# Row tiles in the front and attention products, a weight half prepared later, and a spare gather on GpSimd

## The chip, the cores and the metric

The program runs on all 8 cores of one Trainium2 chip. Each core handles one of 8 sequences, and the cores don't talk to each other. The metric is the device time of one execution in microseconds (us), that of the slowest core; several executions are timed and their median is given. The engines of a core are TensorE (PE in the profile, its weight loads PEld), VectorE (DVE), ScalarE (ACT), GpSimd (POOL) and the queue of SyncE (SP), which issues DMA transfers. They run side by side and wait for each other by semaphores.

## The reference

For each sequence of 512 tokens with 192 channels:

```python
h = weight[x]                                        # rows of an 8000 x 192 table
a = _layernorm(h)                                    # residual stream of the attention layer
n = _ln(a, ln1_w, ln1_b)
k, v, sr = n @ Wk_a.T, n @ Wv_a.T, sigmoid(n @ Wr_a.T)
y = bi_wkv(decay / T, first / T, k, v)               # forward and backward recurrence over tokens
a = a + sr * y @ Wo_a.T
n = _ln(a, ln2_w, ln2_b)
kf = square(relu(n @ Wk_f.T))
a = a + sigmoid(n @ Wr_f.T) * (kf @ Wv_f.T)
h = h + a
h = h + gelu(_layernorm(h) @ in_weight.T + in_bias) @ out_weight
```

`bi_wkv` keeps, in each direction, a weighted sum of values, the sum of the weights and a running maximum of the exponents:

```python
mm = jnp.maximum(m + w, kt)
e1, e2 = jnp.exp(m + w - mm), jnp.exp(kt - mm)
a, b, m = e1 * a + e2 * vt, e1 * b + e2, mm
```

## The kernel before

Everything is unrolled by hand: each engine has one list of instructions in the order of the code, and there is no scheduler. The 512 tokens are four tiles of 128 (j = 0 to 3). The 192 channels are split into a tall part of 128 channels and a low part of 64. After the transposes channels lie on partitions and tokens along the row.

**The front.** SyncE issues ids, small vectors, the attention weights and an identity. VectorE turns ids into row numbers. GpSimd issues four indirect gathers, one for each tile, into `h0` (L319 to L324). VectorE takes mean and variance of each tile (`stats`, `mean_var`) and writes two arguments for each tile into `var_arg` (L550): row 0 for the plain layer norm that gives the residual, row 1 for the two layer norms in a row that give the input of the attention. GpSimd raises them to the power -1/2 (`first_inv_sqrt`, L265) for tiles 0 and 1 together, then tile 2, then tile 3, both rows at once. VectorE scales (`normalise_token`, L567, into `normed`) and makes the residuals of tiles 0 and 1 (`first_residual`, L573).

**TensorE in the front.** TensorE runs a train of 21 products on a zero tile (`still`, L977, `keep_warm`). It then transposes tile after tile (`turn_tokens`, L896 to L902): the tall channels (L900) and the low ones (L901) into PSUM. ScalarE, and VectorE for one piece, move them with scale and shift into `x_a` (tall) and `x_b` (low), half of the sequence (256 tokens) at a time. Then come the keys: a tall product (`keys_a_tall`, L908, weights of 128 rows) and a low one (`keys_a_low`, L918, weights of 64 rows) for each half. All these products are float32; one of them shows as two records in the trace. Behind them stand the values, the keys in scan order for the packed 64-channel slot, and the receptances, 512 columns each (L923 to L931).

**The recurrence.** Three slots (F, G, S) go through VectorE: a running maximum of the keys by a scan (`first_maxima_f`, L633, in two halves for slot F, the second half right behind its keys), distances (L648), then scans of sums (L654). ScalarE takes exponentials (`decay_factors`, L400), GpSimd multiplies, TensorE adds products by the identity (L960).

**Weights of the channel mix.** `kf_w` holds each of two parts of Wk_f as a high part (ScalarE, L370, `high_part`) and the rest (GpSimd, L287, `low_part`). SyncE issues their transfers once the last gather has landed (L247 to L249). ScalarE makes both high parts ahead of the first decay factors (L473 to L475), GpSimd both rests ahead of the first weighed values. The weight halves of `in_w` are split in the same way, with their rests on GpSimd on either side of the first squares.

**Attention output.** `attention_first_half` (L985) multiplies the gated values of tiles 0 and 1 by `wo_w`: both tiles with `zB` (L991), then both with `zA` (L994); VectorE takes statistics of each tile in PSUM (L543). `weigh_state_g` (L687) is VectorE's part of the product of state and weight for slot G. From the first channel-mix products on (`first_chunks`, L1018) TensorE works nearly without a pause to the end.

Of the kernel before, what the change touches and what calls it, by code (L numbers as in the profile page):

```python
# [14 lines left out]
P = 128  # L15
# [9 lines left out]
def tower(nc, ids_in_dram, table, vecs_in_dram, ident_in_dram, w_qkv, w_qkv_b, w_wo, w_kf, w_rf, w_vf, w_in, w_out, w_ln2, out):  # L25
# [13 lines left out]
    TOKENS = ["tiles01", "tile2", "tile3"]  # L39
# [9 lines left out]
    POOL_PRODUCTS = ["A_centre", "F_den", "F_num", "G_den", "S_centre", "G_num0"]  # L49
    DVE_PRODUCTS = ["S_den", "S_num", "G_num1"]  # L50
# [13 lines left out]
    with ExitStack() as ctx:  # L64
# [3 lines left out]
        def sem(name):  # L68
            return ctx.enter_context(nc.semaphore(name))
# [24 lines left out]
        rows = sb("rows", [P, NT], U32)  # L94
        h0 = sb("h0", [P, NT, C])
# [34 lines left out]
        turned_a, turned_b = (ps[:, 0], ps[:, 6]), (ps[:, 1], ps[:, 7])  # L130
# [16 lines left out]
        stored = sem("stored")  # L147
# [114 lines left out]
        def _(pool):  # L262
            g = nc.gpsimd

            def first_inv_sqrt(event):  # L265

                h, cols = ((0, slice(0, 2)), (1, slice(0, 1)), (1, slice(1, 2)))[TOKENS.index(event)]
                pool.wait_ge(var_ready, nth(VARIANCES, event))
                g.tensor_tensor(rstd[:, h, :, cols], var_arg[:, h, :, cols], minus_half[:, :, cols], ALU.pow)\
                    .then_inc(rstd_ready, 1)  # L270
# [45 lines left out]

            g.memset(minus_half[:], -0.5).then_inc(pool_step, 1)
# [41 lines left out]
        def _(act):  # L359
# [888 lines left out]
```

## Time and profile before

| | us |
|---|---|
| median of 3 runs | 77.32 |
| lowest and highest | 76.85, 77.47 |
| the profiled execution | 76.87 |
| its span on the slowest core | 75.0 |
| its spans on cores 1, 2 and 7 | 75.0, 74.9, 75.0 |
| its spans on the other cores | 74.6 to 74.8 |
| PE busy in the span | 67.6 (90%) |
| DVE busy | 50.8 (68%) |
| ACT busy | 41.9 (56%) |
| POOL busy | 38.4 (51%) |

A span runs from the first to the last instruction of a core; the profiled execution's time is 1.87 us more than the longest span. The trace holds every core, and the engines' shares above are those of core 7. The granted TensorE clock is 1.0 or 0.999 on every core.

### The profile page before, as it was taken

The numbers are of one execution on the slowest core, as the hardware profiler recorded it, in microseconds if no ns is written. First come the engines' busy times: TensorE is split into PE (matmuls) and PEld (weight loads), VectorE is DVE, ScalarE is ACT, GpSimd is POOL, SyncE is SP. The second block draws the span as 40 slices with busy tenths as digits, with TensorE's granted clock in tenths as the row PEclk, the third lists the DMA queues.
The fourth block names the chain that finished last, engine by engine and source line by source line (L and its number), as shares of the span: only waits on it lengthen the run. The fifth ranks groups of instructions, "written<-read, shape, count | busy, mean of one in ns | idle before, by whom it ended". The sixth has DMA issues, their size and how long they took to land.

```text
span 75.0 us, 1131 instructions; the slowest of 8 cores (74.6 to 75.0 us)
## 1 busy us (share of the span) xinstructions
PE 67.6 (90%) x365; PEld 54.2 (72%) x365; DVE 50.8 (68%) x147; ACT 41.9 (56%) x82; POOL 38.4 (51%) x43
## 2 busy tenths in 40 slices
PE   0299999999998699999989999999999999999960
PEld 0277884444442446779669999999979989999950
DVE  3530696789999998978987642445539635999720
ACT  6001008839999999999667796400840873680000
POOL 1088774078899999641395969940300259000000
PEclk9999999999999999999999999999999999999999
DMA  0385008989994000000000000000000000100021
GB/s 1 32 164 188 15 14 234 247 174 325 305 303 191 5 0 0 0 0 0 9 0 0 4 0 0 9 0 0 0 0 0 0 4 0 52 0 9 21 84 52
DMA packets 2582, 4.58 MB, mean 61 GB/s; under 512 B 634, under 2 KB 1608, under 8 KB 2576
## 3 DMA queue, kind: packets, MB, share of 16 engines
q1 hardware_dynamic: 2384, 4.40, 21.8%
q0 software_dynamic: 192, 0.10, 0.6%
q8 instruction: 3, 0.05, 0.3%
q14 instruction: 3, 0.02, 0.1%
HBM read 4.40 MB, written 0.39 MB: 64 GB/s over the span
## 4 chain that ended last, share of the span: by engine, by line
PE 55%; DMA 13%; ACT 8%; POOL 8%; issue 6%; DVE 5%; SPq 0%; POOLq 0%; DVEq 0%
PE ps L1060 13%; PE ps L960 9%; DMA raw_kf<-in_w_kf 8%; PE ps L954 3%; PE ps L951 3%; PE ps L957 3%; PE ps L952 3%; PE ps L956 3%; DMA h<-in_table,rows 3%; POOL h L321 3%; PE ps L1089 3%; PE ps L1027 3%; DMA ids<-in_ids 2%; PE ps L943 2%; POOL st_den L303 2%
## 5 line engine op out<-in xcount | busy, mean ns | idle before, releaser
L977 PE MATMUL ps<-still 128*128 128x512 f32 x27 | 10.2, 526 | 3.4 <-DVE still L801 3.4
L977 PEld LDWEIGHTS ps<-still 128*128 128x128 f32 x27 | 6.6, 256 | 5.0 <-DVE still L801 3.4
L276 POOL TENSOR_TENSOR ln_rstd<-ln_arg,minus_half 128x2 f32<-128x2 f32 x4 | 2.9, 727 | 12.2 <-DVE ln_arg L564 12.2
L457 ACT ACTIVATE hid<-ps,vecs 128x256 f32<-128x256 f32 x12 | 5.7, 476 | 4.7 <-PE ps L957 3.5
L1060 PE MATMUL ps<-vf_w,hid 128*128 128x192 f32 x48 | 8.3, 326 | 0.0
L1060 PEld LDWEIGHTS ps<-vf_w,hid 128*128 128x128 f32 x48 | 7.7, 190 | 0.0
L321 POOL DMA_INDIRECT h<-in_table,rows x4 | 4.2, 1058 | 3.8 <-issue 3.8
L315 POOL TENSOR_TENSOR hid<-hid 128x256 f32<-128x256 f32 x9 | 5.3, 615 | 0.6 <-ACT hid L455 0.6
L287 POOL TENSOR_TENSOR kf_w<-raw_kf,kf_w 128x768 fp32r<-128x768 f32 x2 | 3.6, 1816 | 3.5 <-ACT kf_w L370 3.5
L455 ACT ACTIVATE hid<-ps 128x256 f32<-128x256 f32 x12 | 4.3, 381 | 1.5 <-PE ps L957 1.0
L1060 PE MATMUL ps<-out_w,hid 128*128 128x192 f32 x24 | 4.2, 326 | 0.0
L287 POOL TENSOR_TENSOR in_w<-raw_in,in_w 128x768 fp32r<-128x768 f32 x2 | 3.7, 1842 | 0.6 <-DVE normed L598 0.6
L1060 PEld LDWEIGHTS ps<-out_w,hid 128*128 128x128 f32 x24 | 3.9, 190 | 0.0
L654 DVE TENSOR_TENSOR_SCAN st_num<-ps,ev 128x511 f32<-128x511 f32 x3 | 3.6, 1202 | 0.3 <-POOL ev L298 0.3
L785 DVE TENSOR_TENSOR hid_split<-hid,hid_split 128x128 fp32r<-128x128 f32 x12 | 3.5, 292 | 0.4
L543 DVE BATCH_NORM_STATS2 stats<-h 128x6 f32<-128x192 f32 x4 | 1.3, 356 | 3.5 <-DMA h<-in_table,rows 3.5
L654 DVE TENSOR_TENSOR_SCAN st_den<-ps,new_in 128x511 f32<-128x511 f32 x3 | 3.6, 1212 | 0.0
L951 PE MATMUL ps<-act_a,in_w 128*128 128x256 f32 x12 | 3.6, 303 | 0.0
L450 ACT ACTIVATE gate<-ps 128x384 f32<-128x384 f32 x2 | 1.0, 491 | 4.7 <-PE ps L1052 4.6
L745 DVE TENSOR_TENSOR hid<-hid,ps 128x256 f32<-128x256 f32 x3 | 1.3, 421 | 3.3 <-ACT hid L455 3.3
L1089 PE MATMUL ps<-out_split,hid_split 128*128 128x384 f32 x12 | 3.5, 355 | 0.0
L954 PE MATMUL ps<-act_a,in_w 128*128 128x256 f32 x12 | 3.4, 282 | 0.0
(185 smaller groups left out, 207.7 us busy)
## 6 DMA issues: line engine op xcount, KB each, us to landing
raw_kf<-in_w_kf SPq DMA_DIRECT2D x2, 384.0 KB, 4.7
raw_in<-in_w_in SPq DMA_DIRECT2D x1, 768.0 KB, 9.0
vf_w<-in_w_vf SPq DMA_DIRECT2D x1, 576.0 KB, 10.5
out_w<-in_w_out SPq DMA_DIRECT2D x1, 576.0 KB, 12.4
qkv_w<-in_w_qkv SPq DMA_DIRECT2D x1, 416.0 KB
out<-resid SPq DMA_DIRECT2D x4, 96.0 KB, 1.6
wo_w<-in_w_wo SPq DMA_DIRECT2D x1, 288.0 KB, 6.8
raw_rf<-in_w_rf SPq DMA_DIRECT2D x1, 192.0 KB, 6.5
```

Of the source, the lines that this page charges most:

```text
L287: g.tensor_tensor(dst[:, 2 * part + 1, :], raw[:, part, :], dst[:, 2 * part, :].bitcast(F32), ALU.subtract).then_inc(low, 1)
L315: g.tensor_tensor(x, x, x, ALU.mult).then_inc(pool_squared, 1)
L321: g.indirect_dma_start(out=h0[:, j, :], out_offset=None, in_=table, in_offset=bass.IndirectOffsetOnAxis(ap=rows[:, j:j + 1], axis=0), boun ...
L455: a.activation(hid[:, m, half(h)], bank[:, 0:HT], ACT.Relu).then_inc(relu_ready, 1)
L457: a.activation(hid[:, m, half(h)], bank[:, 0:HT], ACT.Gelu, bias=vecs[:, B_IN + m:B_IN + m + 1])\
L654: v.tensor_tensor_scan(state[:, s, write][:, o], keep_bank[s][:, read][:, o], new[:, s, read][:, o], 0.0, ALU.mult, ALU.add).then_inc(st_r ...
L951: mm(o, w[:, 0, cols], act_a[:, 0, c], start=True, stop=False)
L954: mm(o, w[:, 0, cols], act_a[:, 1, c], start=False, stop=False)
L960: ins = mm(bank, lhs, rhs, start=first, stop=done is not None)
L977: mm(bank, still[:, 0:P], still[:], start=True, stop=True)
L1060: ins = mm(o, hid[:, m, j * P:(j + 1) * P], w[:, m, :], start=(m == 0), stop=(m == NH - 1))
L1089: ins = mm(bank, high, out_split[:, m, :, :], start=(m == 0), stop=(m == NH - 1))
```

## The change

GpSimd starts with a gather of 16 rows (`spare`, all of row 0) that nobody reads; it waits for its landing ahead of the first power. The powers for tiles 0 and 1, 2 and 3 cover only row 1 of `var_arg`; row 0 of all four tiles is a fourth event ("residuals"), with its variances written by VectorE behind the scaling of tile 2. Tiles 2 and 3 are transposed into banks of their own, moved by ScalarE and VectorE tile by tile, and their keys are taken in products of 128 columns. The residuals of tiles 0 and 1 stand between the two halves of slot F's maximum. The second part of `kf_w` is made behind the load of the gelu table on ScalarE, and on GpSimd behind the power of the first channel-mix norm; the first half of `in_w`'s rest moves behind the first squares. GpSimd takes over `weigh_state_g`. The first attention products go tile by tile.

```diff
-            for j in range(2):
-                mm(attention_bank(j), zB[:, j * P:(j + 1) * P], wo_w[:, 1, :], start=False, stop=False)
-            pe.wait_ge(z_ready, nth(GATED, "A0"))
-            for j in range(2):
-                mm(attention_bank(j), zA[:, j * P:(j + 1) * P], wo_w[:, 0, :], start=False, stop=True)
+            for j in range(2):
+                mm(attention_bank(j), zB[:, j * P:(j + 1) * P], wo_w[:, 1, :], start=False, stop=False)
+                pe.wait_ge(z_ready, nth(GATED, "A0"))
+                mm(attention_bank(j), zA[:, j * P:(j + 1) * P], wo_w[:, 0, :], start=False, stop=True)
...
+            g.memset(no_rows[:], 0).then_inc(pool_step, 1)
+            pool.wait_ge(pool_step, 1)
+            g.indirect_dma_start(out=spare[:], out_offset=None, in_=table,
+                                 in_offset=bass.IndirectOffsetOnAxis(ap=no_rows[:, 0:1], axis=0),
+                                 bounds_check=VOCAB - 1, oob_is_err=False).then_inc(spare_in, 16)
             g.memset(minus_half[:], -0.5).then_inc(pool_step, 1)
...
-            pool.wait_ge(pool_step, 1)
+            pool.wait_ge(pool_step, 2)
+            pool.wait_ge(spare_in, 16)
             first_inv_sqrt("tiles01")
             first_inv_sqrt("tile2")
             first_inv_sqrt("tile3")
+            first_inv_sqrt("residuals")
             low_part(kf_w, raw_kf, kf_high, kf_low, 0)
-            low_part(kf_w, raw_kf, kf_high, kf_low, 1)
             weigh_values(0)
...
             weigh_state(1, st_num, "G_num", half(0))
+            weigh_state(1, st_num, "G_num", half(1))
             low_part(rf_w, raw_rf, rf_high, rf_low, 0)
             low_part(rf_w, raw_rf, rf_high, rf_low, 1)
             inv_sqrt("mix0")
-            pool.wait_ge(normed_ready, nth(LN, "mix0"))
-            low_part(in_w, raw_in, in_high, in_low, 0)
+            low_part(kf_w, raw_kf, kf_high, kf_low, 1)
             inv_sqrt("mix1")
             square(0)
+            low_part(in_w, raw_in, in_high, in_low, 0)
             low_part(in_w, raw_in, in_high, in_low, 1)
             square(1)
...
-            affine(x_a[:, half(0)], turned_a[0][:, half(0)], slice(0, P), LN1_W).then_inc(xa_ready, 1)
-            affine(x_b[low, half(0)], turned_b[0][up, half(0)], up, LN1_W + 1).then_inc(xb_ready, 1)
-            affine(x_b[up, half_rev(0)], turned_b[0][up, half(0)], up, LN1_W + 1).then_inc(xr_ready, 1)
-            act.wait_ge(x_turned, 4)
-            affine(x_a[:, half(1)], turned_a[1][:, half(1)], slice(0, P), LN1_W).then_inc(xa_ready, 1)
-            act.wait_ge(x1_ready, 1)
-            affine(x_b[up, half_rev(1)], turned_b[1][up, half(1)], up, LN1_W + 1).then_inc(xr_ready, 1)
-            for part in range(2):
-                act.wait_ge(kf_in[part], 16)
-                high_part(kf_w, raw_kf, kf_high, part)
+            affine(x_a[:, half(0)], ps[:, 0, half(0)], slice(0, P), LN1_W).then_inc(xa_ready, 1)
+            affine(x_b[low, half(0)], ps[up, 1, half(0)], up, LN1_W + 1).then_inc(xb_ready, 1)
+            for j in (2, 3):
+                act.wait_ge(x_turned, j + 1)
+                affine(x_a[:, j * P:(j + 1) * P], turned_a[j], slice(0, P), LN1_W).then_inc(xa_ready, 1)
+            affine(x_b[up, half_rev(0)], ps[up, 1, half(0)], up, LN1_W + 1).then_inc(xr_ready, 1)
+            act.wait_ge(x1_ready, 2)
+            affine(x_b[up, half_rev(1)].rearrange("p (j t) -> p j t", j=2), ps[up, 4:6, 2 * P:3 * P],
+                   up, LN1_W + 1).then_inc(xr_ready, 1)
+            act.wait_ge(kf_in[0], 16)
+            high_part(kf_w, raw_kf, kf_high, 0)
             decay_factors(0)
...
             a.preload_act_table_set("gelu_and_others")
+            act.wait_ge(kf_in[1], 16)
+            high_part(kf_w, raw_kf, kf_high, 1)
             normalise_odd(0)
```

TensorE at the start of the program, where the names are those of the section on the kernel. Before:

```order
L900 MATMUL ps<-ident,normed 128x128
L901 MATMUL ps<-ident,normed 128x128
L918 MATMUL ps<-x_b,qkv_b 128x256
L908 MATMUL ps<-x_a,qkv_w 128x256
L918 MATMUL ps<-x_b,qkv_b 128x256
L928 MATMUL ps<-x_a,qkv_w 128x512
```

The same place of TensorE's list after the change, from the transposes of tile 3 (L911, L912) on:

```order
L911 MATMUL ps<-ident,normed 128x128
L912 MATMUL ps<-ident,normed 128x128
L929 MATMUL ps<-x_b,qkv_b 128x256
L919 MATMUL ps<-x_a,qkv_w 128x128
L929 MATMUL ps<-x_b,qkv_b 128x128
L919 MATMUL ps<-x_a,qkv_w 128x128
L929 MATMUL ps<-x_b,qkv_b 128x128
L939 MATMUL ps<-x_a,qkv_w 128x512
```

The low product of the first half stays; the tall and the low one of the second half are now two each, in turn.

VectorE from the last statistics of the front to the first distance. Before (L570 scales, L576 makes residuals, L633 is the maximum in halves):

```order
L570 TENSOR_SCALAR normed<-h,mean_var,rstd 128x192 x2
L581 SCALAR_TENSOR_TENSOR shift<-mean_var,rstd 128x2
L576 TENSOR_SCALAR resid<-h,mean_var,rstd 128x192 x2
L612 TENSOR_SCALAR x_b<-ps,vecs 64x256
L633 SCALAR_TENSOR_TENSOR mx<-wu,ps 128x256
L633 SCALAR_TENSOR_TENSOR mx<-wu,mx,ps 128x256
L648 SCALAR_TENSOR_TENSOR ps<-mx,wu,ps 128x512
```

VectorE at that place after the change:

```order
L586 TENSOR_SCALAR normed<-h,mean_var,rstd 128x192
L573 TENSOR_SCALAR var_arg<-mean_var 128x2x2
L586 TENSOR_SCALAR normed<-h,mean_var,rstd 128x192
L629 TENSOR_SCALAR x_b<-ps,vecs 64x128 x2
L650 SCALAR_TENSOR_TENSOR mx<-wu,ps 128x256
L592 TENSOR_SCALAR resid<-h,mean_var,rstd 128x192 x2
L598 SCALAR_TENSOR_TENSOR shift<-mean_var,rstd 128x2
L650 SCALAR_TENSOR_TENSOR mx<-wu,mx,ps 128x256
L665 SCALAR_TENSOR_TENSOR ps<-mx,wu,ps 128x512
```

The residuals and the shift moved from behind the last scaling to between the two halves of the maximum.

GpSimd from the end of the recurrence to the squares, before (L303 states, L287 rests of weights, L276 powers, L315 squares):

```order
L303 TENSOR_TENSOR st_num<-st_num,weight 128x256
L287 TENSOR_TENSOR rf_w<-raw_rf,rf_w 128x192 x2
L276 TENSOR_TENSOR ln_rstd<-ln_arg,minus_half 128x2
L287 TENSOR_TENSOR in_w<-raw_in,in_w 128x768
L276 TENSOR_TENSOR ln_rstd<-ln_arg,minus_half 128x2
L315 TENSOR_TENSOR hid<-hid 128x256 x6
L287 TENSOR_TENSOR in_w<-raw_in,in_w 128x768
```

GpSimd there after the change:

```order
L306 TENSOR_TENSOR st_num<-st_num,weight 128x256 x2
L290 TENSOR_TENSOR rf_w<-raw_rf,rf_w 128x192 x2
L279 TENSOR_TENSOR ln_rstd<-ln_arg,minus_half 128x2
L290 TENSOR_TENSOR kf_w<-raw_kf,kf_w 128x768
L279 TENSOR_TENSOR ln_rstd<-ln_arg,minus_half 128x2
L318 TENSOR_TENSOR hid<-hid 128x256 x6
L290 TENSOR_TENSOR in_w<-raw_in,in_w 128x768 x2
```

The rest of the second part of `kf_w` took the place of the first half of `in_w`, which went behind the squares.

## Rows read from the trace of the kernel before

**Rows 1.** The chain that ended last, core 7: start us, us, what.

```profile
3.77 4.31 DMA h<-in_table,rows
...
15.60 0.76 DVE mx L633
...
47.68 3.91 PE ps L1060 x24
...
72.59 0.36 DVE resid L789
```

**Rows 2.** Timeline of VectorE, core 2: start us, us, instruction [idle before <-releaser].

```profile
12.39 0.38 DVE L570 TENSOR_SCALAR normed<-h,mean_var,rstd 128x192 f32<-128x192 f32 x1 [0.59 <-POOL rstd L269]
...
12.75 0.66 DVE L576 TENSOR_SCALAR resid<-h,mean_var,rstd 128x192 f32<-128x192 f32 x2
...
15.40 0.75 DVE L633 TENSOR_TENSOR_SCAN mx<-wu,mx,ps 128x256 f32<-128x256 f32 x1 [0.68 <-PE ps L918]
...
72.38 0.36 DVE L789 TENSOR_TENSOR resid<-ps,resid 128x192 f32<-128x192 f32 x1 [1.20 <-PE ps L1060]
```

**Rows 3.** Timeline of VectorE and ScalarE, core 1.

```profile
15.19 0.75 DVE L633 TENSOR_TENSOR_SCAN mx<-wu,mx,ps 128x256 f32<-128x256 f32 x1 [0.55 <-PE ps L918]
...
16.66 0.84 ACT L370 ACTIVATE kf_w<-raw_kf 128x768 fp32r<-128x768 f32 x1 [1.28 <-DMA raw_kf<-in_w_kf]
...
72.56 0.36 DVE L789 TENSOR_TENSOR resid<-ps,resid 128x192 f32<-128x192 f32 x1 [1.20 <-PE ps L1060]
```

**Rows 4.** Timeline of TensorE, core 2.

```profile
3.35 7.83 PE L977 MATMUL ps<-still 128*128 128x512 f32 x21 [3.35 <-DVE still L801]
11.02 0.27 PE L900 MATMUL ps<-ident,normed 128*128 128x128 f32 x1
...
12.36 0.67 PE L908 MATMUL ps<-x_a,qkv_w 128*128 128x256 f32 x2
12.87 0.28 PE L900 MATMUL ps<-ident,normed 128*128 128x128 f32 x1
...
13.19 0.70 PE L918 MATMUL ps<-x_b,qkv_b 64*128 64x256 f32 x2
14.03 0.70 PE L908 MATMUL ps<-x_a,qkv_w 128*128 128x256 f32 x2
14.66 0.70 PE L918 MATMUL ps<-x_b,qkv_b 64*128 64x256 f32 x2
```

**Rows 5.** Timeline of ScalarE, core 2: the first tiles out of PSUM.

```profile
11.65 0.56 ACT L378 ACTIVATE x_a<-ps,vecs 128x256 f32<-128x256 f32 x1 [5.34 <-PE ps L901]
```

**Rows 6.** Timeline of TensorE behind the train, core 7.

```profile
10.96 0.30 PE L900 MATMUL ps<-ident,normed 128*128 128x128 f32 x1 [1.05 <-DVE normed L570]
```

**Rows 7.** Timeline of GpSimd and VectorE, core 7: row numbers, gathers, powers.

```profile
2.59 0.16 DVE L800 SCALAR_TENSOR_TENSOR rows<-ids,negative 128x4 uint32<-128x4 int32 x1
...
3.77 1.23 POOL L321 DMA_INDIRECT h<-in_table,rows  x1 [2.94 <-issue]
5.27 1.00 POOL L321 DMA_INDIRECT h<-in_table,rows  x1 [0.27 <-issue]
...
9.36 1.04 POOL L269 TENSOR_TENSOR rstd<-var_arg,minus_half 128x4 f32<-128x4 f32 x1 [0.56 <-DVE var_arg L556]
...
11.92 0.76 POOL L269 TENSOR_TENSOR rstd<-var_arg,minus_half 128x2 f32<-128x2 f32 x1 [0.78 <-DVE var_arg L556]
```

**Rows 8.** Timeline of TensorE's weight loads, core 7.

```profile
14.87 0.29 PEld L918 LDWEIGHTS ps<-x_b,qkv_b 64*128 64x128 f32 x2 [0.33 <-issue]
```

**Rows 9.** Timeline of three engines, core 7, where the weight's half goes.

```profile
37.05 0.46 ACT L385 ACTIVATE normed<-normed,ln_rstd 128x192 f32<-128x192 f32 x1 [0.92 <-DVE normed L589]
...
39.88 0.88 PE L1027 MATMUL ps<-act_b,kf_w 128*128 128x256 f32 x6
...
52.51 2.13 PE L1060 MATMUL ps<-vf_w,hid 128*128 128x192 f32 x12
```

**Rows 10.** Timeline of VectorE at the attention's output, core 7.

```profile
34.92 0.69 DVE L543 BATCH_NORM_STATS2 stats<-ps 128x6 f32<-128x192 f32 x2 [0.40 <-PE ps L994]
```

More of the change, by code:

```diff
@@ L38, in tower @@
     SLOTS = ["F", "G", "S"]
-    TOKENS = ["tiles01", "tile2", "tile3"]
+    TOKENS = ["tiles01", "tile2", "tile3", "residuals"]
     VARIANCES = TOKENS + LN
@@ L94, in tower @@
         rows = sb("rows", [P, NT], U32)
+        no_rows, spare = sb("no_rows", [16, 1], U32), sb("spare", [16, C])
         h0 = sb("h0", [P, NT, C])
@@ L129, in tower @@
         ps = ctx.enter_context(nc.psum_tensor("ps", [P, 8, T], F32))
-        turned_a, turned_b = (ps[:, 0], ps[:, 6]), (ps[:, 1], ps[:, 7])
+        turned_a = [ps[:, n, j * P:(j + 1) * P] for j, n in enumerate((0, 0, 6, 7))]
+        turned_b = [ps[:, n, m * P:(m + 1) * P] for m, n in ((0, 1), (1, 1), (2, 4), (2, 5))]
         key_a = ps[:].rearrange("p b t -> p (b t)")[:, 2 * T + HT:3 * T + HT]
@@ L265, in first_inv_sqrt @@
             def first_inv_sqrt(event):
-                h, cols = ((0, slice(0, 2)), (1, slice(0, 1)), (1, slice(1, 2)))[TOKENS.index(event)]
+                h, k, cols = ((0, 1, slice(0, 2)), (1, 1, slice(0, 1)), (1, 1, slice(1, 2)),
+                              (slice(0, 2), 0, slice(0, 2)))[TOKENS.index(event)]
+                power = minus_half[:] if event == "residuals" else minus_half[:, 0, cols]
                 pool.wait_ge(var_ready, nth(VARIANCES, event))
-                g.tensor_tensor(rstd[:, h, :, cols], var_arg[:, h, :, cols], minus_half[:, :, cols], ALU.pow)\
-                    .then_inc(rstd_ready, 1)
+                g.tensor_tensor(rstd[:, h, k, cols], var_arg[:, h, k, cols], power, ALU.pow).then_inc(rstd_ready, 1)
             def inv_sqrt(event):
@@ L573, in first_residual @@
             def first_residual(j):
-                dve.wait_ge(rstd_ready, nth(TOKENS, ("tiles01", "tiles01", "tile2", "tile3")[j]))
+                dve.wait_ge(rstd_ready, nth(TOKENS, "residuals"))
                 v.tensor_scalar(resid[:, j, :], h0[:, j, :], mean_var[:, 0, j, 0:1], rstd[:, j // 2, 0, j % 2:j % 2 + 1],
@@ L579, in last_shift @@
             def last_shift():
+                dve.wait_ge(rstd_ready, nth(TOKENS, "residuals"))
                 v.scalar_tensor_tensor(shift[:], mean_var[:, 0, 2:4, 0], -1.0, rstd[:, 1, 0, :], ALU.mult, ALU.mult)\
@@ L685, in weigh_state_s @@
                 v.tensor_tensor(state[:, 2, :], state[:, 2, :], s_weight, ALU.mult).then_inc(dve_prod_ready, 1)
-            def weigh_state_g(state, name, c):
-                dve.wait_ge(w_ready, nth(WEIGHTS, "G"))
-                dve.wait_ge(st_ready, nth(STATES, name))
-                v.tensor_tensor(state[:, 1, c], state[:, 1, c], weight[:, WEIGHTS.index("G"), c], ALU.mult)\
-                    .then_inc(dve_prod_ready, 1)
             def gain(name):
@@ L833, in _ @@
             low, up = slice(0, CB), slice(CB, P)
-            dve.wait_ge(x_turned, 4)
-            affine(x_b[low, half(1)], turned_b[1][up, half(1)], up, LN1_W + 1).then_inc(x1_ready, 1)
+            for j in (2, 3):
+                dve.wait_ge(x_turned, j + 1)
+                affine(x_b[low, j * P:(j + 1) * P], turned_b[j][up, :], up, LN1_W + 1).then_inc(x1_ready, 1)
             first_maxima_f(0)
+            first_residual(0)
+            first_residual(1)
+            last_shift()
             first_maxima_f(1)
@@ L858, in _ @@
             gate_values("A0")
-            weigh_state_g(st_num, "G_num", half(1))
             gain("A1")
@@ L1037, in first_chunks @@
                 pe.wait_ge(low_ready, 2)
+                pe.wait_ge(kf_low, 2)
                 for m in range(3):
@@ L1116, in _ @@
             keys_a_low(1)
+            keys_a_tall(2)
+            keys_a_low(2)
+            pe.wait_ge(xr_ready, 2)
             projection_a(value_a, VA)
             pe.wait_ge(pad_ready, 1)
-            pe.wait_ge(xr_ready, 2)
             projection_b(value_a, VA, value_filled)
@@ L1160, in _ @@
             keep_warm(ring_bank("kf0.0"), 2)
-            pe.wait_ge(kf_low, 2)
+            pe.wait_ge(kf_low, 1)
             first_chunks()
```

37 lines of the change are left out of this document (18 added, 19 removed).

## Prediction, made before the changed kernel was run

> **What bounds the kernel now.** I read the spans of all cores first, because the time is that of the slowest. Cores 1 and 7 take 75.0 us (the table of times), core 2 takes 74.9: three cores within 0.1 us. The chain of waits of core 7 is next [rows 1]: gather, layer norm, first keys, then the running maximum of the first scan slot at 15.60, and from there VectorE, the attention products and a TensorE that hardly pauses, up to the last sum, which starts at 72.59. The same two instructions on the other cores tell most. On core 2 the second half of that maximum starts at 15.40 and the last sum at 72.38, 56.98 apart [rows 2]; on core 7 15.60 and 72.59, 56.99 apart [rows 1]. So behind the maximum the program is a rigid block of 56.98 us, and the reader should ask of every core one thing: what makes the maximum start. Core 1 is the exception: 15.19 and 72.56, 57.37 apart [rows 3]. There ScalarE waited 1.28 us for the second part of the channel-mix weight, which it then split until 17.50, and only then began the decay factors. That delay costs core 1 57.37 - 56.98 = 0.39 us.
>
> Three different things thus set three cores: on core 7 a first gather that took 4.31 us from issue to landing [rows 1], on core 1 the late weight, on core 2 TensorE. On core 2 the train of 21 warming products runs from 3.35 to 11.18, the token transposes stand right behind it at 11.02, and ScalarE gets the first two tiles at 11.65 [rows 4, 5]. The transposes did not wait for the scaled tiles, so scaling those earlier can't start them earlier. On core 7 the same train ended at 9.92 and TensorE waited 1.05 us [rows 6]. The train's length differs by core because its products are slower for longer at the start on some (7.83 against 6.57 us for the same 21).
>
> **The change, part by part.**
>
> *Spare gather.* GpSimd's first gather takes 1.23 us, the next 1.00, and gathers follow each other after 0.27, while 3.77 - 2.76 = 1.01 us pass between the row numbers and the first one [rows 7]. Bounds for what the spare one takes off: nothing (a memset of VectorE ran beside the first gather and may be the cause of its length), and 1.01 - 0.27 + 0.23 = 0.97. I take 0.3, near the 0.23 of the row, because the wait for the rows stays. It can't delay the real ones: from about 0.8, 1.0 to begin, 1.23 long and 0.27 behind it give 3.3, ahead of 3.77.
>
> *Shorter power.* The residual's scale moves out of the first two tiles' power: 1.04 us for four columns against 0.76 for two [rows 7], so 0.28, and about 0.08 of VectorE for one small instruction less. With the 0.3 the last token would be scaled 0.36 to 0.74 earlier, at 12.0 to 12.4 rather than 12.77 (12.39 + 0.38) on core 2 [rows 2].
>
> *What TensorE makes of it.* On core 2 the transposes of tile 3 start at 12.87, right behind the first key product (12.36), which waited for ScalarE's first tile (11.65 + 0.56) and so for the train [rows 4, 5]. All of this stays. An earlier scaled token is worth 0.10 there at most, and I take 0.
>
> *Row tiles in the front.* The key products of the second half were one tall and one low of 256 columns; they become two and two of 128, alternating between weights of 128 rows and of 64. Rows on core 7 show what alternation costs: a weight load of 64 rows, at 14.87, begins 0.33 us after the load before it [rows 8], and products follow each other after 0.63 (14.03 and 14.66 on core 2) [rows 4]. Where the shape stays, 24 records, that is 12 products of 192 columns, take 3.91 us [rows 1], 0.33 each, so that 256 columns should take 0.43 and 128 columns 0.22. A product of another height thus costs 0.20 beside its columns, and one of 128 columns 0.20 + 0.22 = 0.42. On core 2 the low product starts at 13.19; the others follow at 13.82, 14.24, 14.66, 15.08. From the start of the last product to the maximum it was 15.40 - 14.66 = 0.74, less 0.21 for the shorter one: 0.53, so 15.61 [rows 2, 4]. That is 0.21 later than before; the 0.21 for which TensorE waited for ScalarE's half tile (13.82 to 14.03) is won, and the two added products eat it. Bounds: with no gap between shapes VectorE decides (below), 15.35; with the full 0.63 for every short product 13.19 + 4 x 0.63 + 0.74 = 16.45, 1.05 later. I take 0.42, since the 3.91 us show what columns cost.
> The Trainium skill, "TensorEngine Tiling (Array Packing)", Key Properties, says that changing the tiling mode, not just the tile, drains TensorE. By that rule the load at 14.87 waits for the product before it, and the trace agrees with its 0.33 us; it speaks against this part of the change, since five such changes replace three in this stretch.
>
> *VectorE in the front.* The two residuals and the shift, 0.66 and 0.07, leave the shadow of the transposes and stand between the two halves of the maximum. First half: 13.19 + 0.74 = 13.93 to 14.60, then 0.73, so VectorE is free at 15.35 [rows 2, 4]. TensorE at 15.61 hides them by 0.26; without that cover they would set 15.35.
>
> *Sum by core.* Core 2: 15.61 + 56.98 = 72.59, 0.21 later. Core 1: first tile at 11.30, the same steps give 15.26, and the weight no longer stands ahead of the decay factors: 72.24 instead of 72.56. Core 7, if its first gather still lands at 8.08: 0.36 and 0.08 earlier, scaled by 12.65, transposes 12.71, maximum 12.71 + 0.32 + 1.89 + 0.53 = 15.45, end 72.44 instead of 72.59. The latest core ended at 72.59 and ends at 72.59.
>
> *The weight's second half.* ScalarE's 0.84 us [rows 3] move behind the load of the gelu table. The odd tile's scaling started at 37.05 after 0.92 idle [rows 9], so the table was there at 36.13 and the piece ends at 36.97: covered by 0.08, cost 0. Where ScalarE comes late the cover is gone, and up to 0.84 would count. GpSimd's rest, 1.8 us, then lasts from 37.0 to 38.85; TensorE's first product with that half starts at 39.88 [rows 9], 1.0 to spare. The half of the feed-forward weight that stood there moves behind the squares of the first half, 1.8 us more ahead of those of the second, which then end at 50.5; they are wanted at 52.51 [rows 9]. Cost 0, with 2.0 us of cover.
>
> *Attention.* The two statistics of tiles 0 and 1 start at 34.92 behind 0.40 of waiting for TensorE and take 0.69 [rows 10]. Tile by tile, tile 0 is full a product earlier, but tile 1 still comes with the last of the same four products (192 columns, 0.33 each), at about 35.2, and its statistics end 0.35 behind that, as before. Bounds: 0, and 0.35 where the second had only waited for the first. I take 0.02. The state product that leaves VectorE (half a row of 512, some 0.35) was hidden in the wait of 0.40; GpSimd takes it ahead of the rests of `rf_w`, for which it had waited on ScalarE. Gain 0.
>
> Sum: 0.00 - 0.02, so the profiled 76.87 stays about 76.85. The three runs shown have a median of 77.32, 0.45 above it. Part of that I put down to cores like core 1 with a later weight; that wait costs up to 0.39 and is gone, so I take 0.1 off: **77.2 us**.
>
> **The rivals.**
> (a) *The weight and the gather are late in most executions.* For it: cores 1 and 7 are the slowest here, and the median is 0.45 above this execution. Against: core 2 is 0.1 behind them and keeps its floor. If the median's 0.45 and core 1's 0.39 both go, 77.32 - 0.84 = 76.5.
> (b) *Shapes follow each other without a gap.* Against: the 0.33 us loads. Then core 7 sets the end at 72.44 or less, 0.15 off: 77.0 to 77.1.
> (c) *The train ends early on all cores.* Then the earlier tokens count. The latest maximum would have its last token at 12.0: 12.0 + 0.10 + 0.32 + 1.89 + 0.53 = 14.8, TensorE still deciding, 0.6 earlier than 15.40: 76.7. Against: the transposes stand right behind the train on five of the eight cores here, of which core 2 is shown [rows 4].
> (d) *Slower: the short products cost as much as the long ones.* One mechanism, at 13.82 to 15.7 on TensorE: four at 0.63, 1.05 later on core 2, which is 0.84 behind the core that ended last: 77.32 + 0.84 = 78.2. It decides from 0.61 each, where the loss passes 1%. For it: short and long ones load weights of the same size. Against: the columns.
> (e) *The spare gather does nothing.* Then core 7 alone feels it, behind core 2, and the forecast stands.
>
> **How the numbers follow.** The forecast with (e) has 0.52, (b) 0.15, (a) 0.17, (c) 0.04, (d) 0.12. The forecast's own range is 76.9 to 77.5. To leave out no more than two in ten I go down to 76.4 for (a) and (c) and up to 77.9 for a part of (d). What a measurement of this kernel can tell from no change is 1%, 0.77 us. Faster by more: (a), and (c) where it comes with (a), 0.18. Slower by more: 0.10. Within: 0.72.
>
> **What would show it.** On a core whose train ends at 11: ScalarE's first tile still at 11.65, key products 0.42 apart, the second maximum at 15.6 and no earlier than 15.3, last sum 56.98 behind it. First gather 1.0 us long and starting before 3.77. No core with a first decay factor later than the distance. ScalarE's odd tile at 37.0 relative to the same maximum. Wrong if key products come 0.21 or 0.63 apart, if first tiles reach ScalarE before 11 on every core, or if the block behind the maximum is not 57.0 long.

## The result, and the profile after

The changed kernel is slower: a median of 78.49 us against 77.23 for the kernel before, a ratio of 1.0191 with a 95% interval of 1.0151 to 1.0232. The forecast was 77.2, in a range of 76.4 to 77.9. Ratios here and below leave out the executions that count as slow, among them one of the changed kernel's four, which took 79.82 us with a granted clock of 0.978 on cores 0 and 5, and one of e5_keys256, 77.85 us. The profiled execution took 78.49 us, and its longest span is 76.7, that of core 0; before they were 76.87 and 75.0.

The front came out as forecast. The next rows are from the timeline of TensorE on core 2, after the change, the same place as [rows 4] (L911 and L912 are the transposes, L919 the tall and L929 the low key products).

```profile
11.00 0.27 PE L911 MATMUL ps<-ident,normed 128*128 128x128 f32 x1
...
12.35 0.67 PE L919 MATMUL ps<-x_a,qkv_w 128*128 128x256 f32 x2
12.86 0.27 PE L911 MATMUL ps<-ident,normed 128*128 128x128 f32 x1
...
13.17 0.70 PE L929 MATMUL ps<-x_b,qkv_b 64*128 64x256 f32 x2
13.79 0.49 PE L919 MATMUL ps<-x_a,qkv_w 128*128 128x128 f32 x2
14.21 0.48 PE L929 MATMUL ps<-x_b,qkv_b 64*128 64x128 f32 x2
14.63 0.49 PE L919 MATMUL ps<-x_a,qkv_w 128*128 128x128 f32 x2
15.05 0.48 PE L929 MATMUL ps<-x_b,qkv_b 64*128 64x128 f32 x2
```

The transposes begin at 11.00 (11.02 before), and the short key products follow each other every 0.42 us. VectorE's timeline on the same core, to be held against [rows 2]:

```profile
14.51 0.65 DVE L592 TENSOR_SCALAR resid<-h,mean_var,rstd 128x192 f32<-128x192 f32 x2
15.07 0.15 DVE L598 SCALAR_TENSOR_TENSOR shift<-mean_var,rstd 128x2 f32<-128x2 f32 x1
15.57 0.75 DVE L650 TENSOR_TENSOR_SCAN mx<-wu,mx,ps 128x256 f32<-128x256 f32 x1 [0.35 <-PE ps L929]
...
74.21 0.36 DVE L800 TENSOR_TENSOR resid<-ps,resid 128x192 f32<-128x192 f32 x1 [1.20 <-PE ps L1071]
```

The second half of the maximum starts at 15.57, where 15.61 was forecast. But the last sum starts at 74.21: the block behind the maximum is 58.64 us long, and 58.63 to 58.66 on all eight cores. Before, it was 56.96 to 56.99 on six cores; core 1 had 57.37 and core 0, where the second part of the weight was late too, 57.04. So 1.66 us are lost in a stretch that all cores share; by its interval, the ratio stands for 1.2 to 1.8 us. The chain of waits of core 0 shows the place (start us, us, what):

```profile
15.66 0.76 DVE mx L650
...
36.43 0.67 DVE normed L606 x2
...
37.12 1.93 DVE normed L615
...
39.10 0.33 PE ps L954
...
74.30 0.36 DVE resid L800
```

L615 is `normalise_even`: VectorE scales the rows of tile 0, 192 numbers on 128 partitions, for the first channel-mix norm. It takes 1.92 us. In the kernel before, the timelines of VectorE and GpSimd on core 7 read:

```profile
37.05 0.32 DVE L598 TENSOR_SCALAR normed<-normed,ln_rstd 128x192 f32<-128x192 f32 x1
...
37.45 1.84 POOL L287 TENSOR_TENSOR in_w<-raw_in,in_w 128x768 fp32r<-128x768 f32 x1 [0.64 <-DVE normed L598]
```

And after the change, on core 0:

```profile
37.12 1.92 DVE L615 TENSOR_SCALAR normed<-normed,ln_rstd 128x192 f32<-128x192 f32 x1
...
36.18 0.70 POOL L279 TENSOR_TENSOR ln_rstd<-ln_arg,minus_half 128x2 f32<-128x2 f32 x1 [2.24 <-DVE ln_arg L580]
37.12 1.80 POOL L290 TENSOR_TENSOR kf_w<-raw_kf,kf_w 128x768 fp32r<-128x768 f32 x1 [0.24 <-ACT kf_w L380]
```

Before, GpSimd waited 0.64 us for VectorE's scaled tile, of which it reads nothing, and then took up its weight. The change put another weight piece there and dropped the line `pool.wait_ge(normed_ready, nth(LN, "mix0"))`. Now both start at 37.12, GpSimd takes its usual 1.80, and VectorE's instruction ends at 39.04, 0.12 behind GpSimd's.

### The profile page after: what moved, and what is told of

It is laid out like the page before. It is cut to its first block, busy times and chain, and to the rows that moved or that the text cites. A ratio compares the mean times of both kernels' runs of the same rounds, so it can differ in the third digit from the quotient of the medians.

```text
span 76.7 us, 1143 instructions; the slowest of 8 cores (76.1 to 76.7 us)
## 1 busy us (share of the span) xinstructions
PE 68.6 (89%) x369; PEld 55.4 (72%) x369; DVE 52.2 (68%) x145; ACT 42.2 (55%) x83; POOL 40.6 (53%) x47
## 4 chain that ended last, share of the span: by engine, by line
PE 70%; DVE 21%; DMA 2%; issue 2%; POOL 1%; ACT 1%; DVEq 0%
PE ps L1071 13%; PE ps L988 11%; PE ps L971 11%; PE ps L962 3%; PE ps L967 3%; PE ps L965 3%; PE ps L963 3%; PE ps L968 3%; PE ps L1100 3%; DVE mx L659 3%; PE ps L1037 3%; DVE normed L615 3%; DMA ids<-in_ids 2%; PE ps L954 2%; PE ps L919 2%; PE ps L929 2%
## 5 line engine op out<-in xcount | busy, mean ns | idle before, releaser
L988 PE MATMUL ps<-still 128*128 128x512 f32 x27 | 10.7, 548 | 3.3 <-DVE still L812 3.3
L388 ACT ACTIVATE x_a<-ps,vecs 128x128 f32<-128x128 f32 (+1 forms) x3 | 1.5, 493 | 4.4 <-PE ps L912 4.3
L962 PE MATMUL ps<-act_a,in_w 128*128 128x256 f32 x12 | 3.7, 305 | 0.0
L301 POOL TENSOR_TENSOR ev<-new_in,vA 128x512 f32<-128x512 f32 x2 | 2.5, 1274 | 2.0 <-ACT new_in L422 2.0
L954 PE MATMUL ps<-ident,normed 128*128 128x128 f32 x8 | 2.1, 290 | 1.6 <-DVE normed L615 1.5
```

What stands on the lines that cost most here:

```text
L954: nc.tensor.transpose(bank_a[:, c], normed[:, j, 0:P], eye)
L962: mm(o, w[:, 0, cols], act_a[:, 0, c], start=True, stop=False)
L988: mm(bank, still[:, 0:P], still[:], start=True, stop=True)
```

## The experiments

The theory from here on: GpSimd's instruction and VectorE's scaling exclude each other, GpSimd goes first where they meet, and the dropped wait was what kept them apart. The rival: the moved weight, or ScalarE's piece of it, is simply late, and VectorE's 1.92 us is where one sees it. "Block" is the time from the start of the second maximum to that of the last sum; it was read on every core of each run. All versions compute the whole reference.

| kernel | median us | ratio to before (95%) | block us | VectorE's scaling us |
|---|---|---|---|---|
| before | 77.23 | | 56.98 | 0.32 |
| after | 78.49 | 1.0191 (1.0151 to 1.0232) | 58.64 | 1.92 |
| e1_wait | 76.97 | 1.0003 (0.9972 to 1.0033) | 57.04 | 0.32 |
| e2_before_nowait | 78.27 | 1.0151 (1.0107 to 1.0196) | 58.32 | 1.65 |
| e3_split | 77.80 | 1.0086 (1.0055 to 1.0117) | 57.84 | 1.11 |
| e4_psum | 77.21 | 1.0003 (0.9977 to 1.0029) | 57.14 | 0.42 |
| e5_keys256 | 76.55 | 0.9947 (0.9923 to 0.9971) | 57.04 | |
| e6_nospare | 76.99 | 1.0023 (0.9996 to 1.0051) | 57.04 | |
| e7_train17 | 76.88 | 0.9991 (0.9959 to 1.0022) | 57.04 | |
| b1_keys_t17 | 76.29 | 0.9931 (0.9915 to 0.9947) | 57.13 | |
| e8_kfstay | 77.04 | 0.9998 (0.9970 to 1.0025) | 57.04 | 0.32 |
| e9_attn | 76.97 | 0.9993 (0.9961 to 1.0024) | 57.04 | 0.32 |
| b2_wait | 76.29 | 0.9880 (0.9837 to 0.9924) | 57.04 | |

Each ratio is to runs of the kernel before on the same chip, whose median was 77.23 us beside the changed kernel, 77.09 beside e1 to e4, 76.88 beside e5, e6, e7 and b1, and 77.06 beside e8, e9 and b2; so ratios compare better than medians. The block of the kernel before is that of the six cores with the weight in time.

### The wait put back

```diff
             inv_sqrt("mix0")
+            pool.wait_ge(normed_ready, nth(LN, "mix0"))
             low_part(kf_w, raw_kf, kf_high, kf_low, 1)
```

> The changed kernel with one line put back: GpSimd waits for VectorE's scaled tile 0 (normed_ready) ahead of the rest of kf_w's second part. In the changed kernel both instructions start together and VectorE's takes 1.92 us where it took 0.32. Theory (the two engines exclude each other): VectorE's scaling is back at 0.32 us, GpSimd starts its 1.8 us right behind it, its rest is ready at about 39.3 on the clock of core 7 before, ahead of the product that wants it (39.88), and the block from the second maximum to the last sum is 57.0 us instead of 58.6. Time 78.49 - 1.6 = 76.9 (76.5 to 77.2). Rival (ScalarE's piece behind the table load delays its tile, or the rest itself comes late): the block stays near 58.6 or falls by no more than 0.3, time 78.2 to 78.5.

Timelines of VectorE and GpSimd on the slowest core, core 1:

```profile
37.08 0.32 DVE L616 TENSOR_SCALAR normed<-normed,ln_rstd 128x192 f32<-128x192 f32 x1
...
37.48 1.83 POOL L290 TENSOR_TENSOR kf_w<-raw_kf,kf_w 128x768 fp32r<-128x768 f32 x1 [0.64 <-DVE normed L616]
```

The scaling is back at 0.32 us, the block at 57.04, the time at 76.97. One line is worth 1.60 us of block. GpSimd's rest even starts 0.40 us later behind the maximum than in the changed kernel (37.48 - 15.62 against 37.12 - 15.66) and costs nothing, which rules out a late rest of the weight as the cause. ScalarE's piece of it stays where it was.

### The wait taken from the kernel before

```diff
             inv_sqrt("mix0")
-            pool.wait_ge(normed_ready, nth(LN, "mix0"))
             low_part(in_w, raw_in, in_high, in_low, 0)
```

> The kernel before with only its own wait for normed_ready taken out, ahead of the first half of in_w's rest; nothing of the change is in it. Theory: GpSimd starts its 1.84 us at about 36.81, behind the power, VectorE wants to scale tile 0 at 37.05 and can't get done before 38.65, so its instruction takes or waits about 1.6 us more and the time rises to 77.2 + 1.6 = 78.8 (78.4 to 79.0). Rival (the loss in the changed kernel comes from the moved weight or from the front): no change, 77.2.

Core 5, GpSimd and VectorE:

```profile
36.93 1.65 DVE L597 TENSOR_SCALAR normed<-normed,ln_rstd 128x192 f32<-128x192 f32 x1
...
36.65 1.81 POOL L287 TENSOR_TENSOR in_w<-raw_in,in_w 128x768 fp32r<-128x768 f32 x1
```

The kernel without any other edit becomes 1.5% slower, so the fault is not tied to the moved weight: the rest of another weight, an instruction of the same size, does it in that slot too. The time rose by 1.2 us (78.27 against 77.09), less than the 1.6 that was expected, because here GpSimd starts 0.28 ahead of VectorE: it ends at 38.46 and VectorE at 38.58, again 0.12 behind. The scaling grew by 1.65 - 0.32 = 1.33, and the block by 1.34. The expectation's own figures, an end at 38.65 for a start at 37.05, already gave a scaling of 1.60 in all and so a loss of 1.3; it took the length for the loss.

### The instruction cut in two

```diff
-            low_part(kf_w, raw_kf, kf_high, kf_low, 1)
+            pool.wait_ge(kf_high, 2)
+            for n, c in enumerate((slice(0, HID // 2), slice(HID // 2, HID))):
+                ins = g.tensor_tensor(kf_w[:, 3, c], raw_kf[:, 1, c], kf_w[:, 2, c].bitcast(F32), ALU.subtract)
+            ins.then_inc(kf_low, 1)
```

> The changed kernel, its GpSimd instruction for kf_w's second rest cut into two of 384 columns, still without the wait. If GpSimd keeps VectorE out for one whole instruction at a time, VectorE gets in between the two: its scaling takes 0.95 + 0.3 = 1.2 to 1.3 us instead of 1.92, and the time is 78.49 - 0.65 = 77.8 (77.6 to 78.0). If the two share a fixed bandwidth, or if VectorE only gets in when GpSimd's queue is empty, the scaling still takes 1.9 to 2.0 us and the time stays at 78.5.

Core 0:

```profile
37.48 1.11 DVE L618 TENSOR_SCALAR normed<-normed,ln_rstd 128x192 f32<-128x192 f32 x1
...
37.47 1.98 POOL L356 TENSOR_TENSOR kf_w<-raw_kf,kf_w 128x384 fp32r<-128x384 f32 x2 [0.24 <-ACT kf_w L383]
```

VectorE gets in between the two halves: its record ends at 38.59, GpSimd's second half only at 39.45. The block is 57.84 against 58.64, half of the loss is gone, and the time is 77.80, as expected; the scaling is a little shorter than the 1.2 to 1.3 us expected. GpSimd thus keeps VectorE out for one instruction, not for as long as its queue has work, and not by sharing a bandwidth.

### VectorE's source in PSUM

```diff
-                    ins = v.scalar_tensor_tensor(normed[:, j, :], src, mean_var[:, 1, j, 0:1], ln2_w[:],
-                                                 ALU.subtract, ALU.mult)
+                    dst = normed[:, j, :] if j else ps[:, 2, C:2 * C]
+                    ins = v.scalar_tensor_tensor(dst, src, mean_var[:, 1, j, 0:1], ln2_w[:], ALU.subtract, ALU.mult)
...
-                v.tensor_scalar(normed[:, j, :], normed[:, j, :], ln_rstd[:, e, 0:1], None, ALU.mult)\
+                src = normed[:, j, :] if h else ps[:, 2, C:2 * C]
+                v.tensor_scalar(normed[:, j, :], src, ln_rstd[:, e, 0:1], None, ALU.mult)\
```

> The changed kernel, still without the wait; but VectorE keeps the scaled rows of tile 0 in free columns of a PSUM bank and its scaling reads them there instead of from SBUF. GpSimd's 1.8 us instruction still starts beside it. Theory (what collides is the form of VectorE's instruction with source and result both in SBUF): the scaling takes 0.35 to 0.45 us although GpSimd runs, the block is 57.0 to 57.1 long, time 76.9 (76.5 to 77.2). Rival (any VectorE access, or its write to SBUF alone, is kept out while GpSimd runs): 1.9 us again and 78.5.

(In this edit `j` is 0 for tile 0 alone, and tile 1 stays in SBUF.) Core 5:

```profile
36.83 0.42 DVE L616 TENSOR_SCALAR normed<-ps,ln_rstd 128x192 f32<-128x192 f32 x1
...
36.82 1.83 POOL L290 TENSOR_TENSOR kf_w<-raw_kf,kf_w 128x768 fp32r<-128x768 f32 x1 [0.24 <-ACT kf_w L380]
```

Both start together, and neither is held up. The form of VectorE's instruction decides: from SBUF to SBUF it takes 0.32 us alone and waits for GpSimd; from PSUM to SBUF it takes 0.42 beside GpSimd. The price of this form is the block's 57.14 against 57.04. The write to SBUF by itself is not what collides. The kernel before has a second case: on core 7 the next instructions of VectorE, two residuals with one source in PSUM each, ran from 37.29 to 37.90 beside GpSimd's and took the same 0.61 us as on core 0 after the change, where GpSimd was done. The median of 77.21 is just above the 76.5 to 77.2 expected, but 1.0003 of before on its chip.

The Trainium skill, "SBUF — State Buffer", Who interferes with whom, states this as a rule: copies, casts and `tensor_scalar` on VectorE may use a second pair of SBUF ports that it shares with GpSimd, that pair is an exclusive lock held for a whole instruction, and the other engine blocks fully; an instruction outside that mode, with at most one source in SBUF, does not contend. The runs agree with these parts of it: 1.60 us lost at one meeting, 0.80 where the instruction is halved, and with the source in PSUM only the 0.10 by which that form is longer. The same rule gives the pair to the engine that issues first. That order is not tested here: where VectorE is held up, GpSimd's record starts ahead of VectorE's or within 0.02 us of it, and no run lets VectorE start clearly first.

### The weight's move undone

Both parts of `kf_w` are prepared where they were before the change; no wait is put back.

```diff
-            act.wait_ge(kf_in[0], 16)
-            high_part(kf_w, raw_kf, kf_high, 0)
+            for part in range(2):
+                act.wait_ge(kf_in[part], 16)
+                high_part(kf_w, raw_kf, kf_high, part)
...
             low_part(kf_w, raw_kf, kf_high, kf_low, 0)
+            low_part(kf_w, raw_kf, kf_high, kf_low, 1)
...
             inv_sqrt("mix0")
-            low_part(kf_w, raw_kf, kf_high, kf_low, 1)
```

> The changed kernel with only the weight's move undone: both parts of kf_w are made ahead of the first decay factors on ScalarE and ahead of the first weighed values on GpSimd, as before. No wait is put back, but GpSimd has nothing to do between the power of the first channel-mix norm and that of the second. Theory (the collision of the moved instruction is the whole loss): VectorE's scaling takes 0.32 us, the block is 57.0 us where the weight came in time, and on a core whose second part lands late (16.6 or later) the decay factors start late and the block is up to 0.4 longer; time 77.0 to 77.3. Rival (part of the loss sits elsewhere in the change): over 77.6.

Measured: 77.04, no difference to before, and a block of 57.04. With nothing for GpSimd to do in the slot, nothing is lost. It also measures what the move could have gained. ScalarE on core 4 of this run:

```profile
16.12 0.84 ACT L380 ACTIVATE kf_w<-raw_kf 128x768 fp32r<-128x768 f32 x1 [1.04 <-DMA raw_kf<-in_w_kf]
16.99 0.60 ACT L414 ACTIVATE new_in<-ps 128x512 f32<-128x512 f32 x1
```

The weight is late here as it was on core 1 before, and this core's block is 57.15, 0.11 longer than the others'. But its maximum had started at 15.01, a microsecond ahead of the latest core's, so the delay was hidden. Between e8_kfstay (0.9998) and e1_wait (1.0003), each within 0.3%, no difference can be told: a late weight can decide single executions, as on core 1 before, but it is no term that the median shows.

### The front's pieces, one by one

Keys of the second half in one tall and one low product again, on top of e1_wait, with `keys_a_tall(1)` behind ScalarE's piece of tile 3 and `keys_a_low(1)` behind VectorE's:

```diff
-                c = (half(0), slice(2 * P, 3 * P), slice(3 * P, 4 * P))[n]
-                pe.wait_ge(xa_ready, n + 1)
+                c = half(n)
+                pe.wait_ge(xa_ready, 2 * n + 1)
...
-            keys_a_tall(2)
-            keys_a_low(2)
```

> The changed kernel with the wait for normed_ready put back, and the keys of the second half taken in one tall and one low product of 256 columns again, behind ScalarE's and VectorE's pieces for both tiles. Everything else of the change stays. Theory (each change between weights of 128 and 64 rows costs 0.20 us, so the split loses what it gains): from ScalarE's first tile to the second maximum it takes 3.75 to 3.85 us instead of 3.93 to 4.07 on the cores whose train of warming products ends late, 0.2 us less; time 76.97 - 0.2 = 76.8, which is too little to tell by the time alone, so the span between these two instructions decides. Rival (the split gains 0.2 to 0.4 us, as products start before the last tile has come): 4.2 to 4.4 us and 77.2.

TensorE on core 2, then VectorE (core 6 of this execution got its ids at 3.9 us rather than 2.4 and is not used):

```profile
12.31 0.67 PE L920 MATMUL ps<-x_a,qkv_w 128*128 128x256 f32 x2
...
13.13 0.70 PE L930 MATMUL ps<-x_b,qkv_b 64*128 64x256 f32 x2
13.76 0.70 PE L920 MATMUL ps<-x_a,qkv_w 128*128 128x256 f32 x2
14.39 0.70 PE L930 MATMUL ps<-x_b,qkv_b 64*128 64x256 f32 x2
...
15.12 0.75 DVE L651 TENSOR_TENSOR_SCAN mx<-wu,mx,ps 128x256 f32<-128x256 f32 x1
```

ScalarE's first tile came at 11.61 and the maximum at 15.12, 3.51 apart; with the split products it was 15.57 - 11.64 = 3.93 on core 2 after the change. So the split costs 0.42, twice the 0.20 that was expected: four products at 0.42 instead of two at 0.63. Before, the tall product waited until 14.03 for ScalarE's half tile [rows 4]; now ScalarE moves tiles 2 and 3 ahead of the pieces in scan order, the product starts at 13.76 without a pause, and only the split wastes that gain. From ScalarE's first tile to the maximum it was 3.75 before. The time is 0.5% below before.

The spare gather removed, on top of e1_wait (both its memset and its wait go too):

```diff
-            g.memset(no_rows[:], 0).then_inc(pool_step, 1)
-            pool.wait_ge(pool_step, 1)
-            g.indirect_dma_start(out=spare[:], out_offset=None, in_=table,
...
-            pool.wait_ge(spare_in, 16)
```

> The changed kernel with the wait put back and without the spare gather. The first real gather should take 1.23 us again instead of 1.04 and start at 3.77 instead of 3.66: 0.30 later in all. Theory (TensorE's train decides when the first transposes run): on cores whose train ends late nothing moves, only cores with an early train get their second maximum up to 0.3 later; time 77.0, no difference to the kernel with the spare one. Rival (the spare gather shortens the front on every core): 0.3 us slower, 77.3.

The first real gather on GpSimd of core 0, without the spare one, and below it the spare and the first real one of the changed kernel:

```profile
3.76 1.23 POOL L324 DMA_INDIRECT h<-in_table,rows  x1 [2.94 <-issue]
```

```profile
1.79 1.13 POOL L322 DMA_INDIRECT spare<-in_table,no_rows  x1 [0.97 <-POOL no_rows L320]
...
3.66 1.04 POOL L329 DMA_INDIRECT h<-in_table,rows  x1 [0.61 <-issue]
```

The spare gather does what was forecast, 0.10 earlier and 0.19 shorter, 0.3 in all. Its worth in time can't be told: 1.0023 without it and 1.0003 with it, intervals that overlap. On a core whose ids land late it brings less, because it holds VectorE up in its turn, as the next version shows.

The train shortened, on top of e1_wait:

```diff
-            keep_warm(ps[:, 5], 21)
+            keep_warm(ps[:, 5], 17)
```

> The changed kernel with the wait put back and a train of 17 warming products instead of 21. Theory (the train is the floor of the front on the latest cores): ScalarE's first tile comes at about 10.9 on every core instead of 10.7 to 11.7, when the first two tiles are scaled (10.4) and transposed, and the latest second maximum falls from 15.6 to about 15.1; time 76.97 - 0.5 = 76.5. Rival 1 (gathers and norms decide anyway): no change, 77.0. Rival 2 (the products behind a shorter train run at the lower clock): products of 512 columns at 0.43 us per record appear behind the train, the front is longer and the time rises above 77.3.

Core 5, the slowest of this run:

```profile
3.67 5.86 PE L989 MATMUL ps<-still 128*128 128x512 f32 x17 [3.67 <-DVE still L813]
11.09 0.30 PE L912 MATMUL ps<-ident,normed 128*128 128x128 f32 x1 [1.56 <-DVE normed L587]
```

The train ends at 9.53 and TensorE waits 1.56 us for VectorE, which itself waited for gathers: row numbers had come 0.3 late on this core and two gathers were slow to land. The late row numbers look like a second meeting of the kind above. Core 5, GpSimd and VectorE:

```profile
1.78 1.13 POOL L322 DMA_INDIRECT spare<-in_table,no_rows  x1 [0.97 <-POOL no_rows L320]
...
2.50 0.39 DVE L811 TENSOR_SCALAR negative<-ids 128x4 f32<-128x4 int32 x1 [0.84 <-DMA ids<-in_ids]
```

The first step from ids to row numbers took 0.39 us where it takes 0.17, and ended at 2.89, with the spare gather's record (2.91). In ten profiled versions with the spare gather there are seven cores, each of another version, on which it started between 2.50 and 2.57: there it lasts until 2.88 or 2.89 whatever its start, and the first real gather starts at 3.99. Without the spare gather such cores kept 0.17 us and started their gather at 3.90 to 3.93 (core 3 of before, cores 1 and 7 of e2_before_nowait). So on them 0.3 us of gain shrink to 0.1, and in three versions (e3_split, e7_train17, e8_kfstay) such a core was the slowest. The first tile reached ScalarE at 11.77, no earlier than with the long train. The first rival held: on some core of eight the gathers are as late as the train, and the slowest core pays for whichever is latest. ScalarE's first tile came between 10.94 and 11.77 on the eight cores, not at 10.9 on all. The slower products of the second rival did not appear: the transposes behind the train keep their 0.27 to 0.30, the two warming products of 512 columns behind them take 0.71 us together as with the long train, and the mean granted clock of core 5 is 1.000.

The old order of the attention products, on top of e1_wait:

```diff
                     mm(attention_bank(j), zB[:, j * P:(j + 1) * P], wo_w[:, 1, :], start=False, stop=False)
-                    pe.wait_ge(z_ready, nth(GATED, "A0"))
+                pe.wait_ge(z_ready, nth(GATED, "A0"))
+                for j in range(2):
                     mm(attention_bank(j), zA[:, j * P:(j + 1) * P], wo_w[:, 0, :], start=False, stop=True)
```

> The changed kernel with the wait put back and the first attention products in their old order (both tiles with zB, then both with zA). My step says that tile by tile gains 0.02 us at most, since the second tile's statistics wait for the last of the four products either way: from the second maximum to the argument of the first channel-mix norm (ln_arg) 20.27 us with and without it, the block 57.0, time 77.0. Rival (the first tile's statistics count): 20.6 and 77.3.

From the second maximum to `ln_arg`: 35.87 - 15.60 = 20.27 us in the old order on core 2, and 35.89 - 15.62 = 20.27 tile by tile on core 1 of e1_wait. The first tile's statistics do start 0.3 earlier tile by tile, but those of the second wait as before. Worth nothing.

### Put together

> What the runs so far point to, put together: the changed kernel with VectorE's scaling of tile 0 out of PSUM (no collision with GpSimd), keys of the second half in products of 256 columns, and a train of 17. Theory: block of 57.1 us, latest second maximum at about 14.9 instead of 15.6, time 77.1 - 0.7 = 76.4, 1% faster than the kernel before. Rival (the gains overlap, as the shorter train and the joined keys wait for the same last token): 76.6 to 76.8.

> The best of what the runs showed, with the wait instead of PSUM: the changed kernel with the wait for normed_ready, keys of the second half in products of 256 columns, and a train of 17. The block was 57.04 us with the wait and 57.13 with PSUM, so 0.1 less than the version with PSUM (76.29): 76.2, about 0.8% to 1% faster than the kernel before. If the two are the same within their intervals, the 0.1 is below what a timing can tell.

The first takes e4_psum with the joined keys and a train of 17, the second e1_wait with the same two. Both have a median of 76.29, 0.7% and 1.2% below the kernel before of their own runs. The latest second maximum came at 15.25 and 15.26 in the profiled executions, where 14.9 was expected. Both beat before and after, and the 0.1 us between their blocks is below what a timing can tell. How much of it the shorter train adds to the joined keys (0.9947 alone) stays open.

## Why the prediction was wrong, point by point

- **The rigid block, 56.98 us.** Right as a tool, and it found the fault at once. All changed versions without this collision have 57.02 to 57.15; those with the changed front and the wait have 57.04, 0.06 above before. What causes these 0.06 is open; neither the attention order (e9_attn) nor the weight's place (e8_kfstay) moves them. They arise behind the scaling of tile 0, which starts 21.45 us behind the maximum before (core 2) and 21.46 in e1_wait (core 1), and ahead of TensorE's first products with `vf_w`, 31.90 and 31.97.
- **TensorE's train as the floor.** Right on the cores where it was claimed: 11.64 for ScalarE's first tile on core 2 against 11.65. It is not the only floor, as e7_train17 shows; that rival's price of 0.6 us was too high.
- **Row tiles at 0.42 us a product.** Right to the hundredth: 13.79, 14.21, 14.63, 15.05, and the maximum at 15.57 for 15.61. The sum counted the 0.21 us that the end of TensorE's wait gives, but put it down to the row tiles. e5_keys256 shows that ScalarE's new order gives it by itself: with joined products the maximum starts at 15.12, 0.24 earlier behind ScalarE's first tile than before.
- **VectorE's residuals.** Covered by 0.35 us of waiting for TensorE, where 0.26 was forecast.
- **The late weight.** Right as a mechanism (0.11 on one core of e8_kfstay, 0.39 on core 1 before), but the 0.1 us taken off the median for it was not found.
- **Spare gather.** 0.3 forecast, 0.29 measured, no gain in time that can be told. "It can't delay the real ones" looked at GpSimd alone: with late ids it delays them through VectorE, to 3.99. **Shorter power.** The range of 0.36 to 0.74 counts the 0.08 twice (0.28 + 0.08 + 0.30 = 0.66), and so does core 7's "0.36 and 0.08"; measured on core 2 were 0.49 (12.28 against 12.77), and nothing in the forecast hung on it. **Attention:** 0.02 forecast, nothing found.
- **The step that failed: "GpSimd's rest, 1.8 us, then lasts from 37.0 to 38.85 ... Cost 0".** I priced this instruction by who waits for its result, found 1.0 us of cover on TensorE, and set its cost to nothing. Who runs beside it was never asked. It starts within 0.02 us of VectorE's scaling of tile 0, which is on the chain, and holds it for its own length: 1.92 us instead of 0.32, a loss of 1.60. The dropped wait for `normed_ready` appears in no term of my sum. None of the rivals held this mechanism; the slower one, at 0.12, lay in the front and did not occur.
- With the wait put back the sum of all other terms, 0.00 to -0.02, agrees with what was measured: 1.0003, 76.97 us. The interval of 0.3% to either side, some 0.23 us, is too wide to confirm terms of this size one by one.

The trace of before had the sign twice. GpSimd stood idle for 0.64 us ahead of a piece of weight, waiting for an instruction whose result it does not read (the pair of rows above). A wait without data behind it may hold something else apart. And the same scaling, for tile 2 in the second channel-mix norm, already met GpSimd there. Core 7 of the kernel before, GpSimd and VectorE:

```profile
40.98 2.34 POOL L315 TENSOR_TENSOR hid<-hid 128x256 f32<-128x256 f32 x4
...
41.11 0.59 DVE L598 TENSOR_SCALAR normed<-normed,ln_rstd 128x192 f32<-128x192 f32 x1 [0.34 <-POOL ln_rstd L276]
```

The row of GpSimd holds four squares; the first takes 0.61 us and ends at 41.59. VectorE's scaling takes 0.59 us instead of 0.32 and ends at 41.70, 0.11 behind it. It is so on all cores of all versions. Two instructions of one shape and line with lengths of 0.32 and 0.59 would have given the price of a meeting in advance.

## What to carry to other kernels

When a change removes a wait, ask what data it guards; if none, find which two instructions it keeps from running together, and price their meeting at what is left of GpSimd's instruction when VectorE's could start. For work moved into another engine's idle time, check not only when its result is due but which instruction of VectorE runs beside it: a GpSimd instruction of 1.8 us beside a scaling from SBUF to SBUF on the chain costs 1.6, half of it when cut in two, and 0.1 when VectorE reads from PSUM. And between many equal cores, compare one rigid stretch over all of them: it separates what every core pays from what only the latest one does.

## What the runs showed of the hardware that was not expected

- VectorE's scaling of 128x192 from SBUF to SBUF ended 0.12 us behind GpSimd's instruction in the changed kernel and in e2_before_nowait, whether GpSimd had begun 0.28 earlier or in the same hundredth. On core 7 of the changed kernel VectorE's record even begins first, by 0.02 us, and it is still the one that waits (timelines of VectorE and GpSimd):

```profile
36.57 1.93 DVE L615 TENSOR_SCALAR normed<-normed,ln_rstd 128x192 f32<-128x192 f32 x1
...
36.59 1.80 POOL L290 TENSOR_TENSOR kf_w<-raw_kf,kf_w 128x768 fp32r<-128x768 f32 x1 [0.25 <-ACT kf_w L380]
```

- The collision is not seen as idle time. The profile counts VectorE as busy for the 1.92 us, so only the length of one record against its usual 0.32 gives it away.
- A gather of 16 rows takes 1.13 us of GpSimd as the first one, a gather of 128 rows 1.00 to 1.04 behind it and 1.23 where it is the first itself. The memset that VectorE runs beside it, which the prediction kept as a possible cause of the 1.23, still runs beside the first real gather after the change, from 3.67 to 4.15 on core 0, and the gather takes 1.04. So at most 0.04 of the 0.23 can be the memset's.
